# Graph network kernel: each set of gathered rows written four gathers into the next set, and the planning stage in a new order

**Trace summary.** How to read it: one execution, slowest core, us unless ns; L and a number is a source line. 1 busy time by engine, 2 the same in 40 slices (tenths; PEclk the granted TensorE clock), 3 DMA queues, 4 the chain that set the end, 5 groups by cost and what they waited for, 6 DMA issues and landing times.

```text
span 4968.7 us, 98894 instructions
## 1 busy us (share of the span) xinstructions
PE 3843.5 (77%) x25908; PEld 3182.0 (64%) x25909; DVE 3295.9 (66%) x10862; ACT 2570.7 (52%) x5122; POOL 1894.5 (38%) x1889
## 2 busy tenths in 40 slices
PE   5666665559999999999998987888666666666775
PEld 2222222229988888888787987777656566656764
DVE  6999998875567744333333557878656566656767
ACT  1356778884445545554443545656444344444544
POOL 1400000000000000000004777777777777777770
PEclk7888777779999999999998998999888789888897
DMA  2011222237778788777888987777666666666662
GB/s 84 14 79 79 93 93 93 102 131 256 264 249 277 268 273 274 274 281 255 270 257 265 381 326 198 216 205 213 184 173 185 171 186 180 182 174 180 196 194 85
DMA packets 440516, 976.33 MB, mean 196 GB/s; under 512 B 55380, under 2 KB 159244, under 8 KB 421436
## 3 DMA queue, kind: packets, MB, share of 16 engines
q1 hardware_dynamic: 371619, 755.43, 45.4%
q0 software_dynamic: 67168, 218.56, 14.9%
q10 hardware_dynamic: 1593, 0.80, 0.1%
HBM read 777.04 MB, written 197.54 MB: 196 GB/s over the span
## 4 chain that ended last, share of the span: by engine, by line
POOL 33%; PE 29%; DVE 17%; issue 12%; DMA 5%; ACT 3%; ACTq 1%; SPq 1%; DVEq 0%; POOLq 0%; PEldq 0%; PEld 0%
POOL E L673 32%; PE banks L1048 19%; DVE F L1255 8%; DVE F L1256 6%; PE banks L975 6%; DMA CA<-counts_d 4%; PE banks L949 2%; POOL rows_d L684 1%; ACT banks L721 1%; PE banks L1019 1%; ACT stage L734 1%; DMA E<-table_d,IX 1%; ACT stage L732 0%; PE banks L1032 0%; ACTq L404 0%
## 5 line engine op out<-in xcount | busy, mean ns | idle before, releaser
L673 POOL DMA_INDIRECT E<-table_d,IX x1563 | 1636.7, 1047 | 481.9 <-issue 474.0
L949 PE MATMUL banks<-F 128*128 128x392 bf16 x2368 | 630.4, 418 | 397.2 <-DVE F L1256 264.1
L1255 DVE TENSOR_SCALAR F<-F,front 128x392 bf16<-128x392 f16 x2368 | 855.1, 492 | 74.6 <-PE banks L949 67.0
L1123 PE MATMUL banks<-E 128*128 128x129 bf16 x5424 | 427.6, 232 | 517.4 <-DVE E L1494 513.1
L1256 DVE TENSOR_SCALAR F<-F,front 128x128 bf16<-128x128 f16 x2368 | 770.0, 426 | 0.0
L792 ACT ACTIVATE CB<-CA 128x2048 fp32r<-128x2048 uint16 (+1 forms) x312 | 561.5, 1813 | 384.3 <-DMA CA<-counts_d 362.5
L949 PEld LDWEIGHTS banks<-F 128*128 128x128 bf16 x2368 | 272.5, 115 | 755.1 <-issue 713.6
L1123 PEld LDWEIGHTS banks<-E 128*128 128x128 bf16 x5424 | 350.0, 103 | 586.3 <-DVE E L1494 580.7
L1048 PE MATMUL banks<-CA,HS 128*128 128x512 f32 (+1 forms) x2600 | 636.1, 387 | 28.6 <-DMA CA<-counts_d 28.5
L1048 PE MATMUL banks<-CB,HS 128*128 128x512 f32 (+1 forms) x2496 | 599.9, 382 | 0.0
L856 ACT ACTIVATE E<-E 128x130 f32<-128x130 f32 x1808 | 574.9, 392 | 0.5 <-DVE E L1528 0.5
(11 more groups left out here) (237 smaller groups left out, 5000.0 us busy)
## 6 DMA issues: line engine op xcount, KB each, us to landing
CA<-counts_d SPq DMA_DIRECT2D x240, 1024.0 KB, 5.2
E<-rows_d SPq DMA_DIRECT2D x452, 260.0 KB
rows_d<-E POOLq DMA_DIRECT2D x99, 1040.0 KB
AB<-counts_d SPq DMA_DIRECT2D x98, 832.0 KB
counts_d<-stage SPq DMA_DIRECT2D x49, 1600.0 KB, 5.2
AB<-counts_d SPq DMA_DIRECT2D x98, 768.0 KB
E<-dst_d SPq DMA_DIRECT2D x452, 128.0 KB
CA<-counts_d SPq DMA_DIRECT2D x72, 768.0 KB, 5.0
```

Source lines behind the costliest of these rows:

```text
L673: g.indirect_dma_start(GS[:, t % (GSET * GSETS), :], None, table_d, bass.IndirectOffsetOnAxis(ap=IX[:, t:t + 1], axis=0)).then_inc(g_in[k] ...
L949: pe.matmul(banks_f[:, ds(e[k], HJ)], ol[:, c * CH + k, :], oh[:, c * CH + k, :], start=False, stop=True, skip_group_check=True).then_inc( ...
L1123: ins = pe.matmul(o, OHT[:, k, :], QS[:, p, 0:EDG], start=(k & 1 == 0 and p == 0), stop=False, skip_group_check=True)
L1255: ts(oh[:, n % RING, :], io16, KUL[:, 0, n:n + 1], None, ALU.is_equal)
```

**Timings so far.**

| | us |
|---|---|
| median of 3 runs | 4970.68 |
| lowest, highest | 4962.61, 4972.71 |
| profiled execution, its own time | 4970.65 |
| its span (first to last instruction) | 4968.7 |

**Task.**

```python
# layers 1-3
t = x @ W[l].T + b[l];  x = (t + segment_sum(t[src], dst)) * 0.5;  relu between layers
# layers 4, 5: the same sum over edges, scaled by 1/sqrt(degree) of both ends
# layer 6: attention over edges
hihj = concat(x[src], x[dst])
exp_e = exp(silu(bn(hihj @ Wf + bf)))
a = weight[src] * exp_e / segment_sum(weight[src] * exp_e, dst)[dst]
z = silu(bn(hihj @ Wg + bg))
out = bn(segment_sum(a * z, dst)) + x
```

**Modification.** Three parts.

1. *Gathering.* `put(n - 1)` stands after the first four gathers of set n, not after all sixteen. Sets, sizes and DMAs are the same.
2. *Planning.* The visits' bank offsets are now computed on DVE in the 128-partition form (`wint`, `bof`, three more small instructions), and PE turns them (19 products with one output row) right behind the windows' starts; with a second group of 19 narrow products (32 columns) it turns every fourth `wof`. DVE makes the plan straight from PSUM in two instructions where it had four. The turning of the edges moves from ahead of this to between the blocks of keys (blocks 6 to 18), and its copy moves from DVE to ACT. The turning of the weights and `node_vec1` moves behind the keys. The DMAs of `w0raw` and `bias0` move from SP's queue to ACT's, those of `node_vec1` to the front of SP's. POOL's cast to `IX` moves from before the diagonals to after them.
3. *One-hots.* DVE waits for `visit_keys_made` one block of 128 visits at a time, and PE gives the ring's 32 places at its very start (`pe.sem_inc(onehot_used, RING)`), so DVE can write up to 32 visits before PE has begun its products.

```diff
-            g.wait_ge(turned_copied_v, NG)
-            g.tensor_copy(IX[:, :], DTG[:, 1, 0:NT]).then_inc(idx_made, 1)
...
+            g.wait_ge(turned_copied, NG)
+            g.tensor_copy(IX[:, :], DTG[:, 1, 0:NT]).then_inc(idx_made, 1)
...
-            gather(0)
+            AHEAD = 4
+            gather(0, 0, GSET)
             for n in range(1, NSET):
-                if n * GSET < NT:
-                    gather(n)
+                gather(n, 0, AHEAD)
                 put(n - 1)
+                gather(n, AHEAD, GSET)
             put(NSET - 1)
...
             for k in range(NVB):
                 shift(k)
                 if k:
                     keep(k - 1)
+                if k > NVB - NG:
+                    keep_edges(k - 1 - (NVB - NG))
+                if k == NVB - NG:
+                    act.wait_ge(plan_made, 1)
+                    clear(0)
+                    clear(1)
             keep(NVB - 1)
...
+            pe.sem_inc(onehot_used, RING)
             pe.wait_ge(consts_made, 1)
...
+            pe.wait_ge(visit_spans_made, 1)
+            for k in range(NVB):
+                pe.matmul(banks_f[0:1, BO0 + k * P:BO0 + (k + 1) * P], bof[:, k:k + 1], ident[:, :],
+                          start=(k % 4 == 0), stop=(k % 4 == 3), skip_group_check=True)
...
             pe.wait_ge(misc_copied, 2)
-            pe.wait_ge(turned_copied_v, NG)
-            pe.wait_ge(visit_keys_made, NVB)
             pe.wait_ge(plan_made, 1)
-            pe.sem_inc(banks_free, 1)
-            pe.sem_inc(onehot_used, RING)
...
-            v.wait_ge(visit_keys_made, NVB)
+            v.wait_ge(edges_cast, 1)
             for n in range(NV):
+                if n % P == 0:
+                    v.wait_ge(visit_keys_made, n // P + 1)
                 if n % 4 == 0:
                     v.wait_ge(onehot_used, n + 4)
```

More of the change, by code:

```diff
@@ L187, in build @@
         zero = Tf[:, 6260:6261]
-        wrow = HSf[0:1, 4 * S:4 * S + NVB * P]
-        wrow_i = HSf[0:1, 2 * S:2 * S + NVB * P].bitcast(i32)
-        plan = HSf[0:1, 6 * S:6 * S + NCH * CHW].bitcast(i32)
+        plan = HSf[0:1, 4 * S:4 * S + NCH * CHW].bitcast(i32)
+        assert RING * HJ // 2 <= 4 * S and NCH * CHW <= 2 * S
         plan3 = plan.rearrange("p (c k) -> p c k", k=CHW)
         vidx = Tf[:, 6222:6241].bitcast(u32)
+        wint = Tf[:, 2300:2319].bitcast(i32)
+        bof = Tf[:, 2320:2339]
         wvr = Tf[0:NB, 5132:5132 + P]
@@ L452, in build @@
         TOPJ = NB * NTP
-        SP0 = 3 * 512
+        BO0 = 2 * 512
+        EO0 = BO0 + NVB * P
+        assert EO0 % 512 == 3 * P and EO0 + NVB * 32 <= 8 * 512
         def batch(n):
@@ L476, in _ @@
             load_edges(sp, dst, DI)
+            nc_last = (NB - 1) * P
+            v = node_vec1.rearrange("n o -> (n o)")
+            sp.dma_start(wvr[0:NB - 1, :], v[0:nc_last].rearrange("(b p) -> b p", p=P)).then_inc(wv_in, 16)
+            sp.dma_start(wvr[NB - 1:NB, 0:LASTN], v[nc_last:N].rearrange("(b p) -> b p", b=1)).then_inc(wv_in, 16)
             for k, (done, t) in enumerate(((keys_made, KF), (lows_copied, LF))):
@@ L664, in _, with gather @@
             g.sem_inc(gate_g, 1)
-            def gather(n):
+            def gather(n, lo, hi):
                 k = n % GSETS
-                if n >= GSETS:
+                if n >= GSETS and lo == 0:
                     g.wait_ge(g_out[k], n // GSETS * 16)
                     g.sem_inc(gate_g, 1)
-                for t in range(n * GSET, min((n + 1) * GSET, NT)):
+                for t in range(min(n * GSET + lo, NT), min(n * GSET + hi, NT)):
                     g.indirect_dma_start(GS[:, t % (GSET * GSETS), :], None, table_d,
@@ L697, in _ @@
             load_edges(act, src, SI)
+            act.dma_start(w0raw, W0.rearrange("l o d -> o l d")).then_inc(w0_in, 16)
+            act.dma_start(bias0[:, :, :].rearrange("p l f -> p (l f)"), B0.rearrange("l f -> (l f)").partition_broadcast(P)).then_inc(bias_in, 16)
             act.wait_ge(lows_made, 1)
@@ L933, in _ @@
                 ins.then_inc(visit_keys_turned, 1)
+                if k == NVB - NG:
+                    pe.wait_ge(edges_cast, 1)
+                    pe.wait_ge(plan_made, 1)
+                if k >= NVB - NG:
+                    turn_edges(k - (NVB - NG))
+            pe.wait_ge(turned_copied, NG)
+            pe.wait_ge(w0_in, 16)
+            pe.wait_ge(wv_in, 32)
+            for l in range(3):
+                pe.transpose(ps[2][:, l * P:(l + 1) * P], w0raw[:, l, :], ident[:, :])
+            pe.transpose(ps[3][:, 0:NB], wvr, ident[0:NB, 0:NB]).then_inc(misc_turned, 1)
+            pe.wait_ge(visit_keys_made, NVB)
             pe.wait_ge(misc_copied, 2)
-            pe.wait_ge(turned_copied_v, NG)
-            pe.wait_ge(visit_keys_made, NVB)
             pe.wait_ge(plan_made, 1)
-            pe.sem_inc(banks_free, 1)
-            pe.sem_inc(onehot_used, RING)
             with pe.Fori(0, NCH * CH // RING) as i:
```

90 lines of the change are left out of this document (38 added, 52 removed).

**Forecast.** POOL's gather stream and its puts were taken to bound the units, and SP's node_vec1 wait, then the keys, the start. 4970.65 - 12.5 (puts) - 12.3 (start) = 4945.9 us, range 4932 to 4960.

**Outcome.** The edit saved 0.7% of the run time.

| | before | after |
|---|---|---|
| median, beside each other on one chip | 4972.71 (7 runs) | 4933.03 (7 runs) |
| lowest, highest | 4954.62, 4975.66 | 4921.46, 4942.35 |
| profiled execution (before: the one shown above) | 4970.65 | 4941.27 |
| its span | 4968.7 | 4939.5 |
| ratio, 95% interval | | 0.993 [0.9912, 0.9948] |

The change makes the kernel 0.7% faster: 40 us by the medians, 26 to 44 by the interval, 29.4 by the profiled executions.

A forecast was written before the change was run, and what follows sets the result against it.

The forecast's parts named there:

- rival (a): Start and puts: no hold on key gathers, no put waits, PE and ACT the bound; 17.8 + 15.5 us, 4937, chance 0.22.
- Part 1: Puts near the end: 16.5 us earlier, less 3 and 1, gives 12.5 us, bounds 4.5 to 16.5.
- The 3 us of put waits: Last sweep: POOL waits at puts for slow-landing gathers, between 0 and 11 us, taken as 3.
- The 1 us for overlap with DVE: Edge units: more units run beside POOL, whose gathers are slower beside DVE (1.10 for 0.95); 1 us deducted.
- The hold on the key gathers: Start: one key gather stands for DVE's whole 12.7 us burst of 32 one-hots; last issue 60.1, landing 64.5.
- The tail: Start: from the last key landing to PE's first product, transposes, copies and register loads sum to 6.1 us.
- The plan: Start: visit plan made at about 41 us (38 to 45), with wide products 7.0 and narrow ones 3.5.
- SP's waits: Sign in the new profile: SP's waits for puts fewer than 459 us by about 15.
- DVE's gap before visit 32: Sign at the start: after the first one-hots, DVE pauses 15 us or more from visit 32.
- Rival (d): Puts: POOL waits at each of 97 puts for its set's last gather; slower, 5027 at 6.87 us landings; chance 0.06.
- (b): One part only: start gives 5 us, or put waits take all 11; 4952 to 4959, about 4956; chance 0.17.
- (c): Whole kernel: nothing to be measured, within 10 us; about 4966; chance 0.10.

The follow-up runs named there:

- the version without them: Changed kernel with puts six gathers ahead in the last sweep, w0raw/bias0 loads behind the casts, weights turned between key blocks: median 4933.25, ratio 0.9921.
- The additions and multiplications: Kernel before plus two long two-input additions and three one-input multiplications on DVE beside key gathers: 3.6 and 1.9 us each; no total time given.
- the second profile: Changed kernel run again unaltered, beside the kernel before: median 4932.16 us of 5 runs, ratio 0.9914; this profiled execution took 4930.07 us.

**Why the prediction was right, and where its steps were off.**

- *The sign, the places and the additivity* were right; the size was too small. What is measured apart, 23.9 us at visit 32 and 15.1 us in the remainder, makes 39.0 beside 39.7 by the medians (in the profile itself 29.4 were left of it, as above); the forecast had 12.3 + 12.5 = 24.8. That 4933 still lies in the range, by 1.0 us, is owed to the range's fast end, which was rival (a) with faster transposes; from the forecast's own steps it is luck.
- *Part 1* had the right gain, and too much taken off it. Of the 16.5 us that the puts were to give, 15.1 are seen. The 3 us of put waits occurred (3.2 in the last sweep), but the version without them ended no earlier, so they aren't on the path by any amount that can be seen. The 1 us for overlap with DVE can't be told either. Both deductions would lengthen the stream of gathers and not the remainder, and the stream took between 2149 and 2182 us in the kernels other than the one with two gathers ahead.
- *The hold on the key gathers is the step that failed.* "The gather in progress stands for the whole burst" put the last landing at 64.5; it was at 52.8. That alone is 11.7 us: visit 32 at 60.44 instead of 72.0. I had taken the price of a long instruction (6.75 us, the gather of 7.37 in the earlier trace rows) for that of many short ones of the same total length. The additions and multiplications show what it is: the gather waits for one long instruction or two. The diagonal of 18.75 us, the other row, belongs to a stream that had run for 97 us; gathers in the first 12 us of a stream passed in every profile that had any, in 1.27 us at most, also where a diagonal was held later. Why the diagonals are held at times stays open.
- *Rival (a)* had the first half of the mechanism, no hold, and was still 6 us short at the start (17.8 for 23.9). It took four transposes for 1.4 us a round; the last four took 0.65 (53.81 to 54.46 in the rows above), and even in the middle a round took 0.9, less than the 1.29 from one gather to the next, so the keys' landing led and PE and ACT weren't the bound.
- *The tail* from the last landing was estimated at 6.1 us, and from 52.82 to 58.91 it took 6.1 (5.4 in the second profile). The steps don't match one by one: the transposes were shorter than forecast, and 0.73 us for clearing a third pair of banks, which the forecast didn't have behind the keys, stood in the chain. *The plan* was forecast at 41 (38 to 45) and was made at 38.1: the wide products took 4.40 us for the estimated 7.0, the narrow ones 2.44 for 3.5. The price of a product in the rows before, and that of a transpose, had been taken at a lower granted clock. Stretches of the kernel before and of the changed one (columns as in the earlier trace rows; the third number from the end is the granted clock):

```profile
51.33:58.36 7.03, 7.03 (x39) 4.33 (x40) 0.00 (x0) 0.43 (x2) 0.00 (x0) 0.60 0.01 2
63.10:70.80 7.70, 7.25 (x22) 3.03 (x22) 1.53 (x2) 6.91 (x21) 0.00 (x0) 0.54 0.00 0
```

```profile
27.94:32.34 4.40, 4.40 (x43) 3.39 (x41) 3.68 (x14) 0.80 (x2) 3.31 (x4) 1.00 0.88 261
48.66:54.50 5.84, 3.94 (x25) 2.51 (x24) 3.45 (x17) 5.21 (x18) 1.28 (x2) 1.00 0.21 68
```

  Before, the wide products and more than half of the keys' transposes ran at a mean of 0.60 and 0.54, mostly the lower of TensorE's two levels (1.2 GHz); now the wide products and the last rounds ran at 1.00 (2.4 GHz).
- *Edges*: they land 0.95 us later (10.65 instead of 9.70) and the first key gather moves from 24.48 to 25.35, where the forecast had "a few tenths"; in the second profile it is 0.41 and 0.33 us. With the loads of `w0raw` and `bias0` moved behind the casts they landed at 9.87, so those loads are the likely cause.
- *SP's waits* "fewer by about 15 us" was wrong: 462.8 instead of 459.1. The likely reason is that the units start earlier as well, by the start's gain, and so wait for the puts as long as before; the end moves all the same. A sum of waits for a stream that sets the pace doesn't tell how far ahead its results come.
- *Other signs*: DVE's gap before visit 32 was 8.3 us where 15 or more were named, which follows from the hold that didn't occur. The last put was to stand within 3 us of its old distance from the first gather and stands 3.4 further (4827.29 - 2650.86 against 4842.11 - 2669.11).
- *Rival (d)*: four gathers ahead is enough, two are not, and that costs 50 us. (b) and (c) didn't occur.

**What to carry to other kernels.**

Ask of a hold between two engines what its unit is, an instruction or a stream, before pricing it: here the first 64 short instructions of a stream let the other engine's gathers in, and a single long one didn't. Before taking a product's price from a row, look at the granted clock of that stretch. When a producer's order is moved ahead of its slowest landing, put the threshold in numbers (here 6.0 us against landings of up to 6.7 in one stage and less than 5 in the other) and test one step closer. A first-in-series gain (23.9 us at visit 32) reached the end within what the medians can tell (24, interval 22 to 40), although single profiles further down showed anything between 15 and 33 us at the first table gather (the kernel with a gap every 4 visits left out).

**What the runs showed of the hardware.**

- POOL's indirect gather beside DVE: 0.95 us alone; beside one-hots of 0.25 to 0.32 us 0.98 (with a one-hot of 0.42 for each gather) or, in some profiles, 1.17 to 1.27; up to 4.58 beside instructions of 1.9 and 3.6 us, with one tensor input or two.
- POOL's arithmetic beside the same one-hots has two regimes: 0.42 to 0.8 us, or longer, up to 65 us, and both occur in executions of nearly the same program. In five of the six profiles with a long first diagonal DVE's narrow one-hots (128 columns) had a recorded mean of 291 to 347 ns from 120 to 140 us; in the five with a short one it was 242 to 257. The exception is the first profile of the changed kernel (252). What makes a stream go one way or the other stays open.
- The stall that follows in four of them costs 9 to 12 us within the loop, but kernels profiled with and without it don't differ by that in their medians, and I could not separate it from the spread of later stages.
